# First attention: the scores of all four token tiles are summed on TensorE, and VectorE goes tile by tile

### What does this kernel compute?

```python
q = x @ Wq + bq                       # 128 -> 16 heads x 8
kv = (x @ Wdown + bdown) @ Wup + bup  # 128 -> 32 -> 16 heads x 16
k, v = jnp.split(kv.reshape(B, T, H, 2 * Dh), 2, axis=-1)
q, k = apply_rope(q), apply_rope(k)
att = jnp.einsum('bthd,btgd->bthg', q, k) / jnp.sqrt(Dh)
att = jax.nn.softmax(att, axis=-1)
out = jnp.einsum('bthg,btgd->bthd', att, v).reshape(B, T, D)
return out @ Wout + bout
```

### What does the change do?

The reduction of tile 2 on VectorE becomes eight identity matmuls on TensorE, so all four tiles have one layout of products and of keys. Three groups of zero matmuls (4, 7 and 5) stand ahead of the two token transposes and of the first sum, and the group ahead of the second projection goes from 18 to 14. VectorE's order becomes shift and blend of tile 0, shift and blend of tile 1, the shifts of tiles 2 and 3, and then as before. ScalarE takes the exponentials in the order 0 to 3, with its work for the next stages behind the second exponential instead of the third.

```diff
-            SUMMED_BY_PE, BLENT_BY_PE = (0, 1, 3), (0, 2)
-            SHIFTED = (2, 0, 1, 3)
+            SUMMED_BY_PE, BLENT_BY_PE = tuple(range(NTILE)), (0, 2)
+            SHIFTED = SUMMED_BY_PE
...
-                    if n == SHIFTED[-2]:
+                    if n == SHIFTED[1]:
                         ahead(act, slice(1, None))
...
+                self.keep_running(ps[7], 4)
                 turn_tokens(0)
+                self.keep_running(ps[7], 7)
                 turn_tokens(1)
+                self.keep_running(ps[7], 5)
                 sum_scores(0)
                 for s in range(S):
                     turn_values(s)
-                sum_scores(1)
-                sum_scores(BY_POOL)
+                for n in range(1, NTILE):
+                    sum_scores(n)
                 blend(0)
                 project(0)
                 blend(2)
-                self.keep_running(bA[0], 18)
+                self.keep_running(bA[0], 14)
                 project(1)
...
                 def shift(n):
-                    if n in SUMMED_BY_PE:
-                        dve.wait_ge(s_ps, at(SUMMED_BY_PE, n))
-                    else:
-                        dve.wait_ge(prod_done, n + 1)
+                    dve.wait_ge(s_ps, n + 1)
                     src = score[n].rearrange("p (h g) -> p h g", h=H)
-                    if n not in SUMMED_BY_PE:
-                        link(v.tensor_reduce(src, prod[:, n, :].rearrange("p (h g d) -> p h g d", h=H, g=H), AX.X, ALU.add))
...
-                for n in (2, 0, 1):
-                    shift(n)
+                shift(0)
                 pv_products(0)
+                shift(1)
+                pv_products(1)
+                shift(2)
                 shift(3)
-                pv_products(1)
                 normalise(1)
                 normalise(0)
                 pv_products(2)
```

More of the change, by code:

```diff
@@ L425, in key_view @@
             def key_view(n):
-                if n in SUMMED_BY_PE:
-                    return ktok[:, n, :].rearrange("p (d g) -> p g d", d=DH)
-                return ktok[:, n, :].rearrange("p (g d) -> p g d", g=H)
+                return ktok[:, n, :].rearrange("p (d g) -> p g d", d=DH)
             def at(order, n):
@@ L625, in qk_products @@
                     qt = tok[n][:, 0:D].rearrange("p (h d) -> p h d", h=H)
[L626 to L630, removed]
-                    else:
[L632 to L635, removed]
+                    v.tensor_tensor(prod[:, n, :].rearrange("p (d h g) -> p d h g", d=DH, h=H),
+                                    qt.rearrange("p h d -> p d h").unsqueeze(3).broadcast_to([P, DH, H, H]),
+                                    ktok[:, n, :].rearrange("p (d g) -> p d g", d=DH).unsqueeze(2)
+                                    .broadcast_to([P, DH, H, H]), ALU.mult).then_inc(prod_done, 1)
                 def shift(n):
-                    if n in SUMMED_BY_PE:
-                        dve.wait_ge(s_ps, at(SUMMED_BY_PE, n))
-                    else:
-                        dve.wait_ge(prod_done, n + 1)
+                    dve.wait_ge(s_ps, n + 1)
                     src = score[n].rearrange("p (h g) -> p h g", h=H)
-                    if n not in SUMMED_BY_PE:
-                        link(v.tensor_reduce(src, prod[:, n, :].rearrange("p (h g d) -> p h g d", h=H, g=H), AX.X, ALU.add))
                     link(v.tensor_reduce(mx[:, n, :], src, AX.X, ALU.max))
```

### Where does the old version spend its time?

One profiled execution on the slowest core, in us unless ns is written; L12 is line 12 of the kernel. 1 busy time (PEld: TensorE's weight loads), 2 busy tenths in 40 slices (PEclk: granted clock), 3 DMA queues, 4 the chain that ended last, 5 costly groups with the idle time before them and its releaser, 6 DMA issues. The chain is left out here.

```text
span 483.3 us, 6854 instructions; the slowest of 8 cores (479.8 to 483.3 us)
## 1 busy us (share of the span) xinstructions
PE 428.9 (89%) x2330; PEld 315.1 (65%) x2330; DVE 386.4 (80%) x762; ACT 234.2 (48%) x411; POOL 201.9 (42%) x188
## 2 busy tenths in 40 slices
PE   8979899879999998989999985888878999987994
PEld 6757566758888898867777751222246777765673
DVE  5897497677888856388888779999977988858795
ACT  3350775135345434377776276555515777523120
POOL 2864134244444431523664331777731455422101
PEclk9797999998999999999999997899999999999798
DMA  6740200060000001037230070000002230000000
GB/s 148 213 152 1 88 1 1 5 182 0 1 1 1 1 3 23 0 94 169 87 102 0 1 154 0 0 1 0 1 0 93 83 115 1 0 2 0 2 0 23
DMA packets 10875, 21.15 MB, mean 44 GB/s; under 512 B 3060, under 2 KB 5720, under 8 KB 10776
## 3 DMA queue, kind: packets, MB, share of 16 engines
q1 hardware_dynamic: 10376, 18.72, 13.3%
q0 software_dynamic: 320, 1.84, 1.8%
q10 hardware_dynamic: 144, 0.15, 0.1%
HBM read 20.44 MB, written 0.26 MB: 43 GB/s over the span
## 5 line engine op out<-in xcount | busy, mean ns | idle before, releaser
L1187 DVE TENSOR_TENSOR f_hl<-bank,f_hh 128x512 fp32r<-128x512 f32 x92 | 63.1, 688 | 3.9 <-ACT f_hh L927 1.5
L870 POOL TENSOR_TENSOR f_w_l<-f_w_in,f_w_h 128x1024 fp32r<-128x1024 f32 (+1 forms) x19 | 41.0, 2159 | 48.0 <-ACT f_w_h L893 48.0
L1178 DVE CAST f_hh<-bank 128x512 fp32r<-128x512 f32 x66 | 45.5, 689 | 9.5 <-ACT bank L916 8.3
L284 PE MATMUL bank<-still 128*128 128x256 bf16 x382 | 50.2, 287 | 1.4 <-POOL still L324 1.1
L1814 POOL TENSOR_TENSOR m_hc<-m_h,m_cs 128x512 f32<-128x512 f32 x31 | 39.4, 1270 | 23.8 <-DVE m_h L1983 23.8
L880 POOL TENSOR_TENSOR f_acc<-f_acc,f_tmp 128x512 f32<-128x512 f32 x20 | 25.8, 1289 | 49.5 <-DVE f_tmp L1149 49.5
L1905 PE MATMUL bank<-m_hc,idF 128*128 128x512 f32 x64 | 36.9, 666 | 10.0 <-POOL m_hc L1814 10.0
L284 PEld LDWEIGHTS bank<-still 128*128 128x128 bf16 x382 | 38.5, 103 | 10.5 <-issue 3.3
L62 PE MATMUL bank<-f_hh,f_w_h 128*128 128x512 f32 x92 | 40.5, 440 | 4.7 <-DVE f_hl L1187 4.7
L1389 POOL TENSOR_TENSOR a_up_in<-a_up_in 128x256 f32<-128x256 f32 x32 | 24.0, 762 | 49.4 <-DVE a_up_in L1652 49.3
L916 ACT ACTIVATE bank<-bank 128x512 f32<-128x512 f32 x52 | 30.1, 584 | 22.4 <-PE bank L972 22.4
(11 more groups left out here) (379 smaller groups left out, 1101.5 us busy)
## 6 DMA issues: line engine op xcount, KB each, us to landing
f_w_in<-in_f_w SPq DMA_DIRECT2D x19, 512.0 KB, 5.2
a_up_in<-in_a_up SPq DMA_DIRECT2D x5, 512.0 KB, 8.5
f_w_in<-in_f_w SPq DMA_DIRECT2D x8, 256.0 KB, 4.6
m_sel<-in_m_sel POOLq DMA_DIRECT2D x1, 1024.0 KB, 10.9
f_sel<-in_f_sel POOLq DMA_DIRECT2D x3, 256.0 KB, 9.9
a_fw_in<-in_f_w SPq DMA_DIRECT2D x1, 576.0 KB, 6.4
a_cs<-in_a_cs SPq DMA_DIRECT2D x2, 256.0 KB, 7.7
a_wout<-in_a_wout SPq DMA_DIRECT2D x1, 512.0 KB, 11.2
```

Source lines behind the costliest of these rows:

```text
L284: self.nc.tensor.matmul(bank[:, 0:T], self.still[:, 0:P], self.still[:], start=True, stop=True)
L870: pool.tensor_tensor(w_l[:, e % WR, :], w_in[:, e % RAW, :], w_h[:, e % WR, :].bitcast(F32), ALU.subtract).then_inc(w_low, 1)
L1178: v.tensor_copy(hh[:, k % HR, :], hidden).then_inc(h_high, 1)
L1187: v.tensor_tensor(hl[:, k % HR, :], hidden, hh[:, k % HR, :].bitcast(F32), ALU.subtract).then_inc(h_split, 1)
```

### How long did it take before?

| | before |
|---|---|
| median of 3 runs | 485.77 us (484.5 to 516.84) |
| profiled execution, its own time | 485.06 us |
| profiled execution, span of the slowest core | 483.3 us |
| granted TensorE clock, by core | 0.950 to 0.967 |
| TensorE busy | 428.9 us (89%) |
| VectorE busy | 386.4 us (80%) |
| ScalarE busy | 234.2 us (48%) |
| GpSimd busy | 201.9 us (42%) |

### What was expected?

VectorE was taken to set the first attention's pace, TensorE close behind and limiting after the change. 2.0 us from tile 2's earlier blend and 0.9 us before the second projection gave 485.8 - 2.9 = 482.9 us, range 480.7 to 485.3.

### What happened to the run time?

New time over old: 0.9926, so faster.

| | before | changed |
|---|---|---|
| median | 486.56 us (14 runs) | 483.07 us (14 runs) |
| ratio | | 0.9926, 95% interval 0.9915 to 0.9936 |
| profiled execution, its own time | 485.06 us | 482.50 us |
| its span, slowest core | 483.3 us | 480.7 us |
| granted TensorE clock, by core | 0.950 to 0.967 | 0.958 to 0.978 |

The change saves 0.74% (3.6 us). The medians include a few runs in which one die ran at a lower clock throughout; the ratios leave those out, and of the profile of the last experiment only the four cores of the other die are read.

What follows compares the result with a forecast made beforehand.

Steps and rivals of the forecast that it cites:

- The clock stays up, and tile 0 is summed in 3.5 us: First attention, TensorE: zeros fill the gaps before the sums; tile 0's sum takes about 3.5 us instead of 6.23.
- VectorE waits about 0.5 us for each of two exponentials: First attention: VectorE's order shift, blend, shift makes it wait twice for ScalarE's exponential, an estimated 0.5 us each.
- TensorE, not VectorE, sets the start of tile 2's blend, at 32.8 us: First attention: VectorE alone would allow 31.7 us; TensorE's sums and blend give 32.8 us, 2.0 us sooner.
- the two sources of the gain on VectorE: First attention: the 2.29 us reduction of tile 2 and the 1.78 us wait for tile 1's sum both go.
- The second projection gives back 0.9 us: Before the second projection: four fewer zeros and an earlier, faster blend of tile 2 give back about 0.9 us.
- The later stages only start sooner: Behind the first attention and second projection: later stages only start sooner, so 485.8 - 2.9 = 482.9 us.
- The slower side: the clock falls under the longer run of sums, 497.5 us: First attention: sums and blend at 6.23 us each, tile 2's blend about 11.7 us later; slower by over 2%: 0.02.

Runs made afterwards that it cites:

- the last experiment: The kernel before with only the first two groups of zeros (4 and 7, ahead of the token transposes): 483.72 us against 486.08 us, ratio 0.9959.

### Why the prediction came true, and where one of its terms did not

The prediction was 482.9 us (2.9 us less); the changed kernel took 483.07 us at the median, with a ratio of 0.9926, about 3.6 us less. The main cause of the gain is TensorE's clock: in the kernel before, idle gaps of 0.45 and 0.86 us ahead of the two token transposes left TensorE busy for about 0.55 of the time on the slowest core, and the granted clock fell from 1.00 to 0.50 (at about 12.4 us there, between 10.8 and 13.0 us on the eight cores). The sum of tile 0 then ran mostly at half clock (5.5 to 6.4 us). With the gaps filled by zeros the clock stayed at 1.00 and the sum took 3.72 us. The zeros alone, put into the kernel before, gave 0.9930 (0.9907 to 0.9954); everything else of the change, without those zeros, gave 0.9998 (0.9988 to 1.0007). With only the first two of the three groups of zeros in the kernel before, the ratio was 0.9959 (0.9947 to 0.9970).

**The clock stays up, and tile 0 is summed in 3.5 us.** Right: 3.72 us on all cores, with the clock at 1.00 from 10 to 20 us on each. The Trainium skill, page "TensorE: Matmul & The Clock Gate", section "A second HAM failure mode: psum-queue depth-cycling", tells of a kernel in which frequent short idles between groups of matmuls made the clock go up and down. The trace agrees that short idles can bring it down: none of the gaps around the token transposes ahead of the fall was longer than 0.9 us on any core, and on two cores only one of 0.45 us lay ahead of it. The same page of the Trainium skill, section "Why this matters for your kernels", warns of idle gaps between bursts that are longer than any of these; here the short ones were enough, and the measurement decides.

**VectorE waits about 0.5 us for each of two exponentials.** Right: 0.48 us twice.

**TensorE, not VectorE, sets the start of tile 2's blend, at 32.8 us.** Right: the blend of tile 0 ended at about 32.2 us (32.0 said), VectorE waited 1.09 us for it, and tile 2's blend began at 32.88 us on the core that was read (1.85 us earlier on average over the cores, 2.0 said). This is also why the moved reduction brings nothing by itself. All but 0.24 of its 2.29 us went into new waits of 0.96 us for ScalarE and 1.09 us for TensorE; with the zeros alone and the reduction left on VectorE, tile 2's blend began at 32.94 us. One reading was off without effect: VectorE worked without a gap to 22.5 us, not to 24 us, and the 1.78 us of waiting lay between 22.5 and 24.3 us. The prediction counted the 2.29 us as one of the two sources of the gain on VectorE. Its total was right because it then took TensorE's later time, but it did not say that the zeros alone would reach the same place.

**The second projection gives back 0.9 us.** This is the term that was mis-sized. It was read on one core, where the stretch from tile 2's blend to the end of the stage indeed went from 17.34 to 15.97 us. Over the eight cores the mean went from 16.95 to 16.72 us, 0.23 us less. Five of the eight cores still needed 17.2 us. There the blend of tile 2 ran at full clock, TensorE then stood idle for 1.39 us ahead of the projection, and the clock fell behind it, at 43.4 to 44.4 us (granted 0.86 from 40 to 45 us on one of them). So the projection did begin sooner, 9.35 us after the start of tile 2's blend instead of 10.50 us on average, 1.15 us where 0.9 was said; but from there to the end of the first attention it took 7.37 us instead of 6.45. What the prediction left out was the clock behind the projection. Nor are the four fewer zeros shown to have brought the 0.23 us: with the three groups of zeros alone, and 18 still ahead of the second projection, the stretch took 16.70 us. With 18 zeros instead of 14, six of eight cores ended this stretch in 16.0 to 16.3 us, but the kernel's ratio was 0.9946 (0.9924 to 0.9967), no better than with 14. Going from 18 to 14 was not shown to help or to harm.

**The later stages only start sooner.** Not quite: from the end of the first attention to the end of the span the mean of the cores went from 430.06 to 429.09 us, another 1.0 us less. That hid the shortfall of the term before, so it is in part luck that 483.07 us came so near to 482.9: one term was 0.7 us too large, another gain of 1.0 us was not counted, and the kernel before measured 486.56 us over all runs where the prediction started from 485.8. On the slowest core itself this rest became 0.7 us longer (431.1 to 431.9 us), and the first attention 3.3 us shorter. On some cores a half-clock stretch from 108 us on is gone: core 0 was granted 0.97 in the fifty microseconds from 100 us on, and 1.00 after the change. These two kernels were profiled once each, this rest differs by 2.5 us between the cores of one and by 3.8 us between those of the other, and no run isolates it, so its cause is not settled. It was 428.8 us with the zeros alone, and 430.0 and 430.1 us in the two variants that were not faster (no zeros; shifts ahead of the blends).

**The slower side: the clock falls under the longer run of sums, 497.5 us.** It did not happen. The three sums in a row took 10.53 us, at full clock, even where, without the zeros, the sum ahead of them had run mostly at half. (The terms of that case, 14.13 us, five times 6.23, 0.6 and 0.8 us, add up to 46.7 us, not 46.5.)

The order of VectorE's work, which the prediction took as given, was necessary once all sums stood on TensorE. With all four sums on TensorE and the shifts of tiles 0 to 2 ahead of the first blend, VectorE waited 2.52 and 2.57 us for sums, and the ratio was 1.000 (0.999 to 1.001).

### What carries over to other kernels?

Before moving work off the busiest engine, look at the granted clock of the engine that it waits for: here a group of matmuls took 6.2 us in one place and 3.5 us in the next because of what stood before it, and a few zero matmuls in the gaps (16 of them, in gaps that were idle anyway) were worth as much as the whole change, while the new layout and order without them were worth nothing. When work does move, add up the row of work on the engine that receives it; the giver's saving counts only down to that engine's end, and the order has to put other work where the new waits would stand. Where the clock falls at other places on other cores, size a term from all cores, not from the slowest one.

### What did the runs show of the hardware?

- The clock fell though no idle gap was longer than 0.9 us. On the slowest core of the kernel before TensorE had been busy for about 0.55 of each microsecond from 10 to 12 us, and the granted clock went from 1.00 to 0.50 at 12.4 us. It returned only at 19.2 us, though TensorE was continuously busy from 15 us on. On the other cores it fell at 10.8 to 13.0 us; on two of them only one gap, of 0.45 us, stood between the full row of matmuls before the token transposes and the fall.
- Zeros cost nothing where they fit a gap: with 4, 7 and 5 of them (0.61, 0.93 and 0.71 us) the first sum began at 14.20 instead of 14.13 us on the slowest core, and at 13.91 instead of 13.94 us on average over the eight.
- The same program on eight cores fell to half clock at other places on other cores. The stretch behind tile 2's blend took 15.96 us on two cores and 16.96 to 17.43 us on the six others in the kernel before, and after the change 16.0 us on three and 17.1 to 17.2 us on five, with nothing between.
